# Zero matmuls added on TensorE beside a recurrence, and three kinds of VectorE pieces cut differently

## The diff under test

After the first-layer matmuls of each unit `g`, PE runs `FILL[g]` matmuls of 256 columns of a zero tile by a zero tile, into the other half of the same PSUM bank; nothing reads their result. Their number fills the columns of PE work between this unit and the next up to 7700. The signal `s_f1` moves from the last first-layer matmul to the last of these. The copies of the 47 later layer norm tiles, 8 of one chunk of 128 channels by 128 tokens, become 12 of 2 chunks by 43 or 42 tokens, in 12 steps instead of 8. The 64 reciprocals of 16 columns, one in three free steps, become 128 of 8 columns, one in each free step. The semaphore counts follow; `BXO` is the 24 that stood there before. Hunks that only follow the counts are left out.

```diff
--- before.py
+++ after.py
@@ -65,7 +65,9 @@
 
 NPS = 4 * NI
 W2N = 4
+BXO = 24
 NE = 8
+NEM = 12
 Z4 = (0, 64, 128, 192, 256)
 Z6 = (0, 43, 86, 128, 171, 214, 256)
 G = 13
@@ -95,7 +97,7 @@
         return 256 * (b - 1) + 64 * v - 4
     if b >= 5:
 
-        return 256 * (b - 1) + 24 + 64 * v
+        return 256 * (b - 1) + BXO + 64 * v
     return 104 + 36 * v if b == 1 else 256 * (b - 1) + 52 + 42 * v
 
 
@@ -167,6 +169,21 @@
 LN_LAST = {}
 
 
+def ne(n):
+
+    return NE if n < NPREP else NEM
+
+
+def c_eq(n):
+
+    return NE * min(n, NPREP) + NEM * max(n - NPREP, 0)
+
+
+def last_ev(n):
+
+    return LN_STEP[n, 30 + ne(n)]
+
+
 def c_nq(n):
 
     return 7 + n if n else 0
@@ -180,7 +197,7 @@
     else:
         st = []
         LN_LAST[n] = LN_BASE[n] + (76 if n == NPREP else 62)
-    ev = place(DVE_FREE, LN_LAST[n] + (11 if n < 4 else 13 if n < NPREP else 10), NE)
+    ev = place(DVE_FREE, LN_LAST[n] + (11 if n < 4 else 13 if n < NPREP else 10), ne(n))
     for i, t in list(enumerate(st)) + list(enumerate(ev, 31)):
         LN_AT[t] = (n, i)
         LN_STEP[n, i] = t
@@ -301,20 +318,20 @@
 for _h in range(NPS - 1):
     assert Q_STEP[_h] + 14 < TH_STEP[_h + 1, 0]
 for _n in range(1, NLN - 1):
-    assert LN_STEP[_n, 38] < LN_LAST[_n + 1] + 8, _n
+    assert last_ev(_n) < LN_LAST[_n + 1] + 8, _n
     assert LN_LAST[_n] < (LN_STEP[_n + 1, 8] + 14 if _n + 1 < NPREP else LN_BASE[_n + 1] + 40), _n
 LN_POOL = {LN_BASE[_n]: (_n, 0) for _n in range(NPREP, NLN)}
 LN_POOL.update({LN_BASE[_n] + 25: (_n, 1) for _n in range(NPREP, NLN)})
 for _b in range(1, NB // 2):
-    assert LN_STEP[LN_OF["s", 2 * _b + 1], 38] < bx_step(_b, 0) + 1
-
-ALV_STEPS += place(DVE_FREE, FS + 8, 64, 3)
-B2_STEP = ALV_STEPS[73] + 2
+    assert last_ev(LN_OF["s", 2 * _b + 1]) < bx_step(_b, 0) + 1, (_b, last_ev(LN_OF["s", 2 * _b + 1]), bx_step(_b, 0))
+
+ALV_STEPS += place(DVE_FREE, ALV_STEPS[9] + 4, 128)
+B2_STEP = ALV_STEPS[137] + 2
 assert B2_STEP + 40 < p_base(0) + 60
-assert LN_STEP[NLN - 1, 38] + 8 < R0
+assert last_ev(NLN - 1) + 8 < R0
 LN_TR = {LN_LAST[_n] + 1: _n for _n in range(1, NLN)}
 LN_LD = {LN_LAST[_n] + 1: _n + 2 for _n in range(1, NLN - 2)}
-XM_ST = {LN_STEP[_n, 38] + 1: _n for _n in range(2, NLN) if LN_TILES[_n][0] == "m" and LN_TILES[_n][1] % 2 == 1}
+XM_ST = {last_ev(_n) + 1: _n for _n in range(2, NLN) if LN_TILES[_n][0] == "m" and LN_TILES[_n][1] % 2 == 1}
 WCM_AT = {t: x for x, t in WCM_STEP.items()}
 OADD_AT = {OUT_STEP[_j, 8 * _f + 7] + 1: (_j, _f) for _j in range(NJ - 1) for _f in range(2)}
 Y_AT = {OUT_STEP[_j, 15] + 6: _j for _j in range(NJ - 1)}
@@ -365,6 +382,31 @@
         assert _x == _nt
         TR_BX[_x] = _nb
         _nt += 1
+
+
+FILL_TO = 7700
+
+
+def pe_columns(t):
+
+    n = 0
+    if t in F1_AT:
+        n += (DC + 1) * 256
+    if t in F2_AT:
+        n += 4 * 256
+    if t in BX_AT:
+        n += 2 * (DC + 1) * 256
+    if t in WCM_AT:
+        n += (DC + 1) * 512
+    if t in LN_TR:
+        n += 128 * DC
+    return n
+
+
+FILL = {}
+for _g in range(NI * HC):
+    _n = sum(pe_columns(_t) for _t in range(f1_step(_g), f1_step(_g + 1)))
+    FILL[_g] = max(0, (FILL_TO - _n) // 256)
 
 
 def c_bxe(b):
@@ -503,6 +545,7 @@
             return run.rearrange("p (t c k) -> p c t k", c=n, k=2)[:, :, :, 1]
 
         f1_ps = [pk[1 + p].ap()[:, 0:256] for p in range(2)]
+        idle_ps = [pk[1 + p].ap()[:, 256:512] for p in range(2)]
         acc = pk[3].ap()
         al2_ps = [pk[3].ap(), pk[2].ap()]
         al1_ps = pk[1].ap()[:, 0:HC]
@@ -817,7 +860,7 @@
                     for f in range(2):
                         cs = slice(512 * f, 512 * (f + 1))
                         i = gpsimd.tensor_tensor(out=b2_sb[0:3, cs], in0=b2_sb[0:3, cs], in1=zb[f][0:3, :], op=ALU.mult)
-                        i._wait_ge(s_rc, 33 + 32 * f)
+                        i._wait_ge(s_rc, 65 + 64 * f)
                         i.then_inc(s_b2, 1)
                     thirds(b2_hi, b2_sb, s_b2, 8, 2)
                 if t in LN_POOL:
@@ -894,9 +937,16 @@
                     dst = xmT
                     if p == 0 and s == 0 and b >= 1:
                         vector.wait_ge(s_xst, 16 * b)
-                i = vector.tensor_copy(
-                    out=dst.rearrange("p (c t) -> p c t", c=DC)[:, p, 128 * s:128 * (s + 1)],
-                    in_=tr_pk[n >= NPREP][:, 128 * p:128 * (p + 1)])
+                if n < NPREP:
+                    i = vector.tensor_copy(
+                        out=dst.rearrange("p (c t) -> p c t", c=DC)[:, p, 128 * s:128 * (s + 1)],
+                        in_=tr_pk[0][:, 128 * p:128 * (p + 1)])
+                else:
+                    q, r = divmod(p, 3)
+                    a, z = (0, 43, 86, 128)[r], (0, 43, 86, 128)[r + 1]
+                    i = vector.tensor_copy(
+                        out=dst.rearrange("p (c t) -> p c t", c=DC)[:, 2 * q:2 * q + 2, 128 * s + a:128 * s + z],
+                        in_=tr_pk[1].rearrange("p (c t) -> p c t", c=DC)[:, 2 * q:2 * q + 2, a:z])
                 if p == 0:
                     i._wait_ge(s_tq, n + 1)
                 i.then_inc(s_eq, 1)
@@ -1029,8 +1079,8 @@
                                                  scalar1=1e-30, scalar2=None, op0=ALU.max)
                         i.then_inc(s_alv, 1)
                     else:
-                        c0 = 16 * (p - 10)
-                        i = vector.reciprocal(out=zb[c0 // 512][0:3, c0 % 512:c0 % 512 + 16], in_=al2[0:3, c0:c0 + 16])
+                        c0 = 8 * (p - 10)
+                        i = vector.reciprocal(out=zb[c0 // 512][0:3, c0 % 512:c0 % 512 + 8], in_=al2[0:3, c0:c0 + 8])
                         if c0 % 128 == 0:
                             i._wait_ge(s_alv, c0 // 128 + 2)
                         i.then_inc(s_rc, 1)
@@ -1320,6 +1370,9 @@
                         tensor.wait_ge(s_b1d, 32)
                     i = tensor.matmul(out=f1_ps[g % 2], lhsT=b1r[0:3, 128 * c:128 * (c + 1)], rhs=ones[0:3, :],
                                       start=False, stop=True)
+                    for k in range(FILL[g]):
+                        i = tensor.matmul(out=idle_ps[g % 2], lhsT=zero[:, 0:128], rhs=zero[:, 0:256],
+                                          start=(k == 0), stop=(k == FILL[g] - 1))
                     i.then_inc(s_f1, 1)
                 if t in F2_AT:
                     for n in (F2_AT[t], F2_AT[t] + 1):

...
```

More of the change, by code:

```diff
@@ L288 @@
 for _n in range(NPREP, NLN):
-    assert LN_STEP[_n, 38] < LN_LAST[_n] + 32, (_n, LN_STEP[_n, 38] - LN_LAST[_n])
+    assert last_ev(_n) < LN_LAST[_n] + 35, (_n, last_ev(_n) - LN_LAST[_n])
 EV_STEP = {}
@@ L604, in _ @@
                     i = LN_TILES[n][1] // 2
-                    sync.wait_ge(s_eq, NE * (n + 1))
+                    sync.wait_ge(s_eq, c_eq(n + 1))
                     sync.dma_start(out=xnt_d[i, :, :], in_=xmT).then_inc(s_xst, 16)
@@ L882, in ln @@
                     i.then_inc(s_nq, 1)
-                elif 31 <= i_ < 31 + NE:
+                elif i_ >= 31:
                     ln_ev(n, i_ - 31)
@@ L1048, in _ @@
                 if t == PK6_STEP:
-                    vector.wait_ge(s_eq, NE * NPREP)
+                    vector.wait_ge(s_eq, c_eq(NPREP))
                     vector.memset(bank[NW][:, HB:384], 0.0).then_inc(s_clr, 1)
@@ L1182, in ln_tr @@
                 if n >= 1:
-                    tensor.wait_ge(s_eq, NE * n)
+                    tensor.wait_ge(s_eq, c_eq(n))
                 if n >= NPREP:
@@ L1268, in _ @@
                     if b >= 5 and t < HALF:
-                        tensor.wait_ge(s_eq, NE * BX_TR[b, v])
+                        tensor.wait_ge(s_eq, c_eq(BX_TR[b, v]))
                     if b < 5:
-                        tensor.wait_ge(s_eq, NE * (LN_OF["s", 2 * b + 1] + 1))
+                        tensor.wait_ge(s_eq, c_eq(LN_OF["s", 2 * b + 1] + 1))
                     elif b < NB // 2:
```

## The computation

```python
# x: 4 x 8192 x 1024 fp32, w1: 4096 x 1024, w2: 1024 x 4096
xn = _layernorm(x)
Bx = jnp.einsum('bld,ed->ble', xn, W_B) + b_B
def step(h, bx_t):
    h = jnp.tanh(A * h + bx_t)
    return (h, h)
_, hs = jax.lax.scan(step, h0, jnp.swapaxes(Bx, 0, 1))      # 8192 steps
s = jnp.einsum('lbd,ed->lbe', hs, W_C) + b_C
# bw = alpha * sign(w), alpha = mean(|w|) over each row
f = _gelu_exact(jnp.einsum('bsd,hd->bsh', xn, bw1) + b1)
g = _silu(jnp.einsum('bsh,dh->bsd', f, bw2) + b2)
return x + s * g
```

## The kernel as it stood

| | us |
|---|---|
| median of 3 timed runs (lowest, highest) | 3350.28 (3345.93, 3351.17) |
| profiled execution, its own time | 3328.0 |
| span of the slowest core in it | 3326.4 (cores 3315.3 to 3326.4) |
| busy PE / DVE / ACT / POOL | 2258.7 / 3081.4 / 3040.5 / 1198.1 |
| mean granted clock of PE, by core | 0.751 to 0.769 of full speed |
| DVE idle ahead of `L1011` / `L918`, ended by PE | 1.5 / 1.7 |
| ACT idle ahead of `L1148`, ended by PE | 6.2 |

### One profiled run, no edit

How to read it: one execution, slowest core, us unless ns; L and a number is a source line. 1 busy time by engine, 2 the same in 40 slices (tenths; PEclk the granted TensorE clock), 3 DMA queues, 4 the chain that set the end, 5 groups by cost and what they waited for, 6 DMA issues and landing times.

```text
span 3326.4 us, 99023 instructions; the slowest of 8 cores (3315.3 to 3326.4 us)
## 1 busy us (share of the span) xinstructions
PE 2258.7 (68%) x13025; PEld 1376.9 (41%) x13025; DVE 3081.4 (93%) x32627; ACT 3040.5 (91%) x32878; POOL 1198.1 (36%) x1659
## 2 busy tenths in 40 slices
PE   4676645667666767676677777777777777777742
PEld 3444423444444444444444444444444444444421
DVE  7888899999999999999999999999999999999987
ACT  7999989999999999999988888888888888888876
POOL 5655645766665666566301111111111011011110
PEclk7666756777777787778778777877787778787775
DMA  6454422544444445454445454444444445444421
GB/s 199 155 166 159 134 68 81 144 143 136 141 140 135 140 135 147 129 155 141 135 127 156 136 149 146 144 149 146 140 160 129 156 136 161 137 139 145 128 86 49
DMA packets 228808, 457.42 MB, mean 138 GB/s; under 512 B 23462, under 2 KB 56486, under 8 KB 223663
## 3 DMA queue, kind: packets, MB, share of 16 engines
q1 hardware_dynamic: 226812, 448.96, 44.6%
q0 software_dynamic: 1184, 2.11, 0.4%
q10 hardware_dynamic: 150, 0.02, 0.0%
HBM read 394.35 MB, written 58.74 MB: 136 GB/s over the span
## 4 chain that ended last, share of the span: by engine, by line
DVE 54%; ACT 39%; PE 4%; issue 2%; DMA 0%; POOL 0%; SPq 0%; DVEq 0%; POOLq 0%; ACTq 0%
DVE pk L987 22%; ACT pk L1116 21%; DVE pk L999 19%; DVE pk L1011 6%; ACT pk L1101 5%; ACT stage L1122 3%; ACT d L1148 3%; ACT thb L1171 2%; ACT h_odd L1165 2%; DVE zb L929 2%; DVE raw L918 2%; ACT raw L1165 1%; PE pk L1280 1%; PE pk L1314 1%; ACT stage L1165 1%
## 5 line engine op out<-in xcount | busy, mean ns | idle before, releaser
L999 DVE TENSOR_TENSOR_SCAN pk<-pk,d 128x6 f32<-128x6 f32 (+1 forms) x15456 | 1628.1, 166 | 204.5 <-ACT pk L1116 6.5
L1116 ACT ACTIVATE pk<-pk 128x3 f32<-128x3 f32 (+1 forms) x15453 | 1522.4, 157 | 224.5 <-DVE pk L999 4.9
L1314 PE MATMUL pk<-xfT,w1r 128*128 128x256 bf16 x4096 | 675.1, 320 | 717.5 <-ACT h_odd L1165 356.6
L987 DVE TENSOR_TENSOR_SCAN pk<-pk,d 128x4 f32<-128x4 f32 x12160 | 1144.7, 162 | 17.7 <-ACT pk L1096 0.4
L1101 ACT ACTIVATE pk<-pk 128x2 f32<-128x2 f32 x12156 | 1101.2, 157 | 31.9 <-DVE pk L987 1.8
L1314 PEld LDWEIGHTS pk<-xfT,w1r 128*128 128x128 bf16 x4096 | 433.3, 112 | 905.6 <-issue 807.0
L1011 DVE TENSOR_TENSOR pk<-pk,al 128x64 f32<-128x64 f32 (+2 forms) x2512 | 521.1, 207 | 1.5 <-PE pk L1321 1.5
L843 POOL TENSOR_SCALAR thb<-thb 128x512 f32<-128x512 f32 x64 | 95.5, 1492 | 960.8 <-ACT thb L1171 960.8
L851 POOL TENSOR_TENSOR raw<-raw 128x512 f32<-128x512 f32 x62 | 78.3, 1262 | 769.5 <-DVE raw L918 769.5
L1280 PE MATMUL pk<-xsT,wb_sb 128*128 128x256 bf16 x1984 | 346.9, 333 | 0.0
L1347 PE MATMUL pk<-w2r,h_odd 128*128 128x256 bf16 x2048 | 312.6, 307 | 9.8 <-DMA w2r<-s_d 9.8
(11 more groups left out here) (115 smaller groups left out, 2595.4 us busy)
## 6 DMA issues: line engine op xcount, KB each, us to landing
w1r<-s_d SPq DMA_DIRECT2D x512, 256.0 KB, 3.1
w2r<-s_d SPq DMA_DIRECT2D x512, 256.0 KB, 3.5
raw<-w SPq DMA_DIRECT2D x32, 1024.0 KB, 5.5
xq<-xp SPq DMA_DIRECT2D x32, 512.0 KB, 5.3
s_d<-stage SPq DMA_DIRECT2D x64, 256.0 KB, 2.9
xq<-xm SPq DMA_DIRECT2D x32, 512.0 KB, 4.8
q_d<-qb SPq DMA_DIRECT2D x64, 256.0 KB, 3.8
raw<-xm SPq DMA_DIRECT2D x32, 512.0 KB, 4.5
```

What stands on the lines that cost most here:

```text
L987: i = vector.tensor_tensor_scan(out=um_ps(v, t % 8), data0=hm_ps(v, t % 8), data1=d1s[:, sl, 2 * c0:2 * (c0 + n)], initial=0.0, op0=ALU.mu ...
L999: i = vector.tensor_tensor_scan(out=u_ps(w, bk, t % 8), data0=h_in, data1=d1s[:, sl, 2 * c0:2 * (c0 + n)], initial=0.0, op0=ALU.mult, op1= ...
L1116: i = scalar.activation(out=h_out, in_=pairs(u_ps(w, bk, t % 8)), func=AF.Tanh)
L1314: i = tensor.matmul(out=f1_ps[g % 2], lhsT=w1r[g % 3][:, 128 * dc:128 * (dc + 1)], rhs=xfT[i_ % 2][:, 256 * dc:256 * (dc + 1)], start=(dc ...
```

## Forecast, written ahead of the run

The recurrence, rounds of scans on DVE and tanh on ACT, was taken to set the time. Savings of 2.5 + 1.5 + 6 = 10 us, perhaps a little more, gave 3339 us, range 3322 to 3354.

## Timing with the edit

About level: a run takes 0.49% more time than it did.

The changed kernel took 3362.5 us (median of 5 runs, 3361.7 to 3363.4) against 3346.3 us for the kernel before on the same chip: a ratio of 1.0049, 95% interval 1.0038 to 1.0059. It is 16 us slower.

What follows compares the result with a forecast made beforehand.

Steps and rivals of the forecast that it cites:

- Shorter copies save 2.5 us: Layer norm copies of 47 tiles on DVE: 376 copies at 8 ns, 3.0 us, less 0.5 us for more filled gaps.
- narrower reciprocals 1.5 us: 64 reciprocals of 226 ns overrun the step's gap by about 30 ns, 1.9 us; half the width removes 1.5 us.
- The fill holds the clock near 1.00: TensorE windows filled to 7700 columns, 3.2 us of a 5.2 us window, keep the granted clock near 1.00, against 0.50.
- PE waits that the warmer clock gives back: 6 us: ACT waited 6.2 us for Bx, DVE about 3 us for TensorE; held warm, this might give back 6 us.
- No fill falls where a Bx group is: Fill adds nine matmuls to windows with three second-layer pairs, 21 to those with none, none where a Bx group falls.
- More pieces cost only the filled gaps on DVE (0.5 us): Twelve copy pieces of 86 elements fit the gap; four more filled gaps per tile cost an estimated 0.5 us.
- PE is rarely last: TensorE is rarely last: ACT waited 6.2 us for Bx in the whole run, DVE about 3 us for TensorE.
- The way to a slower time was named: Clock not held: fill takes 6.4 us, DVE waits 1.2 us in some 50 windows, 60 us, giving 3400 us; slower 0.17.

Runs made afterwards that it cites:

- first three experiments: The whole change, the fill alone and the pieces alone, each against the kernel before on one chip: 1.0032, 1.0013 and 1.0004.
- last three: Whole change with long copies kept but late, at most 9, or at least 9 fill matmuls, against the kernel before: 1.0062, 1.0027, 0.9996.

## Afterwards

### Why the prediction was wrong

It said that the time would fall from 3350 to 3339 us. The kernel was 16 us slower on its chip (ratio 1.0049) and 11 us slower on a second chip (1.0032).

**The main cause.** The copies in twelve steps make PE's inputs late, and PE meets that lateness in units that got little or no fill: it idles, its clock falls, and the heavy work and the fill that follow bring the first layer's signal too late. A unit is one first-layer group and the 13 steps up to the next. The last copy of a tile comes 4 steps later (34 of the 47 tiles) or 10 (13 of them), in some up to the very step of the Bx group, and the evacuation of the second layer's bank is pushed back by up to ten.

The numbers are *long rounds*: the time over 0.4 us of all rounds of the recurrence longer than 0.45 us, in steps 1250 to 4095 (the part with four chains), mean of the cores. The whole change had 18.1 us of them, the fill alone 4.0, the pieces alone 6.4, the kernel before 0.9. With the old form of the copies kept and only their lateness put in, beside the fill, it was 22.1 us. With at least nine fill matmuls in every unit, the twelve-step copies unchanged, it was 3.8 us, and the ratio 0.9996.

In one unit looked at closely PE idled 2.12 us for the evacuation with no fill to run. The granted clock went from 1.00 in one stretch of 2.6 us through 0.82 to 0.52, the 1.2 GHz level in nearly all of the last. The second layer, Bx, first layer and fill took 8.2 us where they took 6.7 at 2.4 GHz. The first layer's signal was then late, and DVE and ACT, whose rounds are the path, both stood still.

- *Shorter copies save 2.5 us, narrower reciprocals 1.5 us.* Right in sum. With the pieces alone steps 1056 to 1250 took 77.2 us against 77.7, and the rest of the four-chain part, its long rounds left out, 1130.0 against 1133.3: 3.8 us in all. The old reciprocals run across step 1250, so the two shares aren't parted. A copy went from 213 ns to 194 or 189, a reciprocal from 226 ns to 176.
- *The fill holds the clock near 1.00.* Right behind step 4096, where stretches between 1640 and 3100 us read 0.98 to 1.00 on cores 6 and 7 of the first chip. With the four chains, where it mattered, they read 0.91 to 0.97, and in the three heaviest units the mean was 0.82 on the second chip. The Trainium skill, in "TensorE: Matmul & The Clock Gate", section "What's actually happening", says that a gate sets the clock by how busy TensorE has recently been, at half rate when idle; by that rule, idle time and not load is the danger. The trace agrees: the clock fell behind an idle wait of 2.12 us, and nine more matmuls in that gap kept it at 1.00.
- *PE waits that the warmer clock gives back: 6 us.* Right as mechanism, a little too large: steps 4095 to 8191 took 4.4 us less on the second chip, and their long rounds behind step 4096 fell from 6.5 to 0.4 us. With at most nine fill matmuls, at a mean clock of 0.85, only 0.4 us came back.
- *No fill falls where a Bx group is.* The prediction read this off the change (such units have 0 or 3 fill matmuls) and passed over it. It was the step that failed, together with the next. The three units of the four-chain part with a Bx group and the most second-layer work had the longest idle time of all, 2.6 us each, against 0.5 us with the fill alone, and the clock of the heaviest work is set in them.
- *More pieces cost only the filled gaps on DVE (0.5 us), and PE is rarely last.* This counted the copies' length and not their last step. It took PE for an engine that is rarely last from the waits of before, and didn't ask which later step each PE group waits for. PE's waits for the copies, 3.5 us on core 7 in that part before, were 31.1 us in the change on the second chip, and steps 1250 to 4095 took 13.6 us more, where the prediction expected a gain.
- *The way to a slower time was named* as a clock not held and a signal that rises behind 7700 columns, with DVE waiting 1.2 us in some 50 units. The signal was indeed late behind the fill, but in 12 to 16 long rounds per core, not 50, and for 11 to 16 us, not 60. The length of the fill has a share: with at most nine fill matmuls the long rounds fell from 18.1 to 13.4 us, while some grew at the lower clock.

The sum on the second chip: +0.8 us in steps 1056 to 1250, +13.6 to step 4095, -4.4 behind it, 10.0 against 10.9 measured.

What stays open: which of the two latenesses, of the copies or of the evacuation, costs more, and which units needed more fill: the kernel with at least nine everywhere raised 45 with a Bx group and 45 without in steps 1250 to 4095. On the first chip the slowest core took 404 ns per step, ahead of the fill and beside it. The profile of the kernel before has no such core (401 ns on its core 7), and whether it is from that chip isn't known. The kernel before took 3346.3 us there and 3330.2 on the second chip, so it probably had a slow core there too; how the 5 us between the two chips' differences are made up stays open.

What a signal ahead of the fill would give was not measured: the fill writes the bank of the tile that DVE and ACT then work on. The Trainium skill, in "PSUM — Partial Sum Buffer", section "PSUM bank collisions raise a hardware error", says that two engines must not use one bank and the same partitions at once; no run here shows it, and all eight banks are taken.

### What to carry to other kernels

When work on one engine is cut into more pieces, ask first when the *last* piece lands and which other engine waits for it; the sum of the pieces' lengths says nothing of that. Dummy matmuls that keep TensorE's clock up belong where it would idle ahead of heavy work: a rule that fills light stretches and leaves the heavy ones alone leaves the idle wait that lowered the clock just there. Every matmul in front of a signal is part of that signal's delay.

### What was not expected of the hardware

- The clock can fall behind short waits: on core 7 around step 2899 PE was idle for 1.51 us, worked for 1.3, was idle for 2.12, and the stretches of 2.6 us from 1196.0 us on read 0.82 and 0.52, after 1.00. Fill of 1.1 us in that gap, which left 1.03 us idle, kept 1.00.
- A fill of 21 matmuls of 256 columns took 2.5 us at the high clock, though the mean of one is listed as 274 to 276 ns, which times 21 is 5.8 us: matmuls overlap, so the listed mean is no price of one.
- The same program runs its rounds at 400 to 404 ns on different cores, with no wait behind it that the profile shows: 400 and 401 ns on the chip of the first three experiments, 400 to 403 on that of the last three, and 404 on one core of the chip of the first timing (medians of steps 400 to 800).
- A reciprocal took 226 ns for 16 columns and 176 ns for 8, so between these two forms a column costs about 6 ns, and a copy of 128 by 128 took 213 ns where 128 by 86 took 194.
